# The end of an RWKV-and-attention kernel, its idle products in rounded fp32, and a new order of stages

## The diff under test

In the tail, the value products of pair 6 come before pair 7's transposes on TensorE, and ScalarE copies their result out before pair 7's transposes; the output's transposes go without the carrier copy on VectorE and without ScalarE's copy to SBUF, and VectorE takes the norm's statistics and the normalised values from PSUM. In pro1 each fill is two products of an identity in rounded fp32 (fp32r), which ScalarE copies at the start; TensorE waits for that copy once, before pro1. SCHEDULE, BEFORE, FILL and SLOTS have new orders and numbers. Over all stages FILL counts 57 in pro0 and 83 in pro1 before, 54 and 90 after.

```diff
-SCHEDULE = {(0, 'start'): ['ln1', 'red', 'xhat'], (0, 'a'): ['yh', 'xT'], (0, 'b'): ["Y'"], (0, 'c'): ['V00', 'mixin'], (1, 'a'): ['mix0', 'hrstd', 'mix1'], (1, 'b'): ['attT'], (1, 'c'): ['V01'], (2, 'a'): ['mix2'], (2, 'b'): ['dec1', "YT'", "yst'"], (3, 'a'): ['wo', 'xhat2'], (3, 'b'): ['dec2', 'kr', 'vg'], (3, 'c'): ['x2T', 'V10'], (4, 'a'): ['V11', 'vr0', 'scan0'], (4, 'b'): ["yn'"], (5, 'a'): ['vr1', 'scan1'], (6, 'a'): ['vr2', 'scan2'], (6, 'b'): ['takex'], (7, 'a'): ['vr3', 'scan3', 'kkrr'], (7, 'b'): ["OT'"], (7, 'c'): ['ffn']}
+SCHEDULE = {(0, 'start'): ['ln1', 'red', 'xhat'], (0, 'a'): ['yh', 'xT'], (0, 'b'): ["Y'"], (0, 'c'): ['V00', 'mixin'], (1, 'a'): ['mix0', 'hrstd', 'mix1'], (1, 'b'): ['attT'], (1, 'c'): ['V01'], (2, 'a'): ['mix2'], (2, 'b'): ['dec1', "YT'"], (3, 'a'): ['wo', "yst'", 'xhat2'], (3, 'b'): ['dec2', 'kr', 'vg'], (3, 'c'): ['x2T', "yn'", 'V10'], (4, 'a'): ['vr0', 'scan0'], (4, 'b'): ['vr1', 'V11'], (5, 'a'): ['scan1'], (5, 'b'): ['takex'], (6, 'a'): ['vr2', 'scan2'], (7, 'a'): ['vr3', 'scan3', 'kkrr'], (7, 'b'): ["OT'"], (7, 'c'): ['ffn']}
...
-BEFORE = {'pro0': ['ln1', 'xhat', 'xT', 'mixin', 'mix0', 'mix1', 'mix2', 'takex', 'dec1', 'dec2', 'kr', 'vg', 'vr0', 'scan0', 'vr1', 'vr2', 'scan1', 'vr3', 'scan2', 'scan3'], 'pro1': ['red', 'ln1', 'xhat', 'yh', 'xT', 'mixin', 'mix0', 'hrstd', 'mix1', 'attT', 'mix2', 'dec1', 'wo', 'xhat2', 'dec2', 'kr', 'x2T', 'takex', 'vg', 'vr0', 'scan0', 'vr1', 'scan1', 'kkrr', 'vr2', 'vr3', 'scan2', 'ffn', 'scan3']}
+BEFORE = {'pro0': ['ln1', 'xhat', 'xT', 'mixin', 'mix0', 'takex', 'mix1', 'mix2', 'dec1', 'dec2', 'kr', 'vg', 'vr0', 'scan0', 'vr1', 'vr2', 'scan1', 'scan2', 'vr3', 'scan3'], 'pro1': ['red', 'ln1', 'xhat', 'yh', 'xT', 'mixin', 'mix0', 'hrstd', 'mix1', 'attT', 'mix2', 'dec1', 'wo', 'dec2', 'kr', 'xhat2', 'x2T', 'vg', 'vr0', 'takex', 'scan0', 'vr1', 'scan1', 'kkrr', 'vr2', 'vr3', 'scan2', 'ffn', 'scan3']}
...
-FILL = {('pro0', 'xT'): 9, ('pro0', 'mixin'): 9, ('pro0', 'dec2'): 1, ('pro0', 'vr2'): 5, ('pro1', 'red'): 17, ('pro1', 'vr0'): 4, ('pro0', 'scan1'): 5, ('pro0', 'vr0'): 8, ('pro1', 'mixin'): 11, ('pro1', 'mix1'): 4, ('pro0', 'mix1'): 5, ('pro1', 'xT'): 11, ('pro1', 'scan3'): 10, ('pro1', 'mix0'): 3, ('pro1', 'scan2'): 2, ('pro0', 'ln1'): 1, ('pro0', 'dec1'): 3, ('pro1', 'attT'): 6, ('pro0', 'scan2'): 5, ('pro1', 'scan0'): 2, ('pro0', 'scan3'): 1, ('pro0', 'vr3'): 5, ('pro1', 'ln1'): 2, ('pro1', 'ffn'): 1, ('pro1', 'vr3'): 1, ('pro1', 'dec1'): 3, ('pro1', 'kkrr'): 1, ('pro1', 'mix2'): 2, ('pro1', 'vr2'): 3}
-SLOTS = {'pe': ['scores', 'a', 'project', 'turn', 'b', 'attend', 'c'], 'act': ['exp0', 'qk', 'exp1', 'a', 'b', 'turned', 'norm', 'c', 'attended'], 'dve': ['max0', 'max1', 'a', 'qk', 'b', 'sums', 'turned', 'c'], 'pool': ['a', 'norm', 'c', 'b'], 'pe0': ['attend6', 'turn', 'project', 'start', 'attend7'], 'act0': ['attend6', 'turned', 'qk', 'start', 'attend7'], 'dve0': ['turned', 'start', 'qk']}
+FILL = {('pro0', 'xT'): 9, ('pro0', 'mixin'): 9, ('pro0', 'dec2'): 1, ('pro0', 'vr2'): 5, ('pro1', 'red'): 17, ('pro1', 'vr0'): 7, ('pro0', 'scan1'): 5, ('pro0', 'vr0'): 8, ('pro1', 'mixin'): 9, ('pro1', 'mix1'): 4, ('pro0', 'mix1'): 5, ('pro1', 'xT'): 11, ('pro1', 'scan3'): 12, ('pro1', 'mix0'): 3, ('pro1', 'scan2'): 5, ('pro1', 'attT'): 6, ('pro0', 'scan2'): 3, ('pro1', 'scan0'): 5, ('pro0', 'vr3'): 5, ('pro1', 'ln1'): 1, ('pro1', 'vr3'): 1, ('pro1', 'dec1'): 3, ('pro1', 'kkrr'): 1, ('pro1', 'mix2'): 2, ('pro1', 'vr2'): 3}
+SLOTS = {'pe': ['scores', 'a', 'project', 'turn', 'b', 'attend', 'c'], 'act': ['exp0', 'qk', 'exp1', 'a', 'turned', 'b', 'c', 'attended', 'norm'], 'dve': ['max0', 'max1', 'a', 'qk', 'b', 'sums', 'turned', 'c'], 'pool': ['b', 'a', 'norm', 'c'], 'pe0': ['attend6', 'turn', 'project', 'start', 'attend7'], 'act0': ['turned', 'attend6', 'qk', 'start', 'attend7'], 'dve0': ['turned', 'start', 'qk']}
...
+        ident_r = sb("ident_r", [P, P], F32R)
...
+            act.wait_ge(setup, START_STEPS)
+            act.activation(ident_r[:, :], ident[:, :], ACT.Copy).then_inc(round_s, 1)
...
             def tail():
+                attended("tail", B - 1, NP - 2)
                 turned(B - 1, NP - 1)
-                attended("tail", B - 1, NP - 2)
                 attended("tail", B - 1, NP - 1)
-                stage("tail", B, "YT'")
...
                 dve.tensor_tensor(y_sb[:, :], ps[:, 0:E], zres[:, :], ALU.add).then_inc(free, 1)
+                if section == "tail":
+                    return
                 dve.wait_ge(free, use(section, "Y'", b)[2] + 1)
...
-                bank, _, before = use(section, "YT'", b)
-                dve.wait_ge(scr_free[bank], before + 1)
+                bank, ready, before = use(section, "YT'", b)
+                if section == "tail":
+                    dve.wait_ge(scr_ready, ready)
+                    rows = scr[bank][:, 0:E].rearrange("p (t n) -> p t n", t=ET)
+                else:
+                    dve.wait_ge(scr_free[bank], before + 1)
+                    rows = yn
                 for t in range(ET):
-                    last = dve.bn_stats(st3[:, t, :], yn[:, t, :])
+                    last = dve.bn_stats(st3[:, t, :], rows[:, t, :])
...
+                rows = yn
+                if section == "tail":
+                    rows = scr[use(section, "YT'", b)[0]][:, 0:E].rearrange("p (t n) -> p t n", t=ET)
                 for t in range(ET):
-                    last = dve.tensor_scalar(yn[:, t, :], yn[:, t, :], mv3[:, t, 0:1], rstd3[:, t:t + 1],
+                    last = dve.tensor_scalar(yn[:, t, :], rows[:, t, :], mv3[:, t, 0:1], rstd3[:, t:t + 1],
...
             def tail():
+                attend(False, B - 1, NP - 2)
                 turn_probs(False, B - 1, NP - 1)
-                attend(False, B - 1, NP - 2)
                 output("tail", B, range(NP - 2))
                 attend(False, B - 1, NP - 1)
                 output("tail", B, range(NP - 2, NP))
-                output_to_rows("tail", B)
+                read("tail", B, "Y'")
+                turn(scratch("tail", B, "YT'"), y_sb).then_inc(scr_ready, 1)
                 output_turned("tail", B)
...
-                for _ in range(FILL.get((section, name), 0)):
-                    pe.matmul(o_ps[:, 0:P], ident[:, :], ident[:, :], start=True, stop=True)
+                idle, times = (ident, 1) if section == "pro0" else (ident_r, 2)
+                for _ in range(times * FILL.get((section, name), 0)):
+                    pe.matmul(o_ps[:, 0:P], idle[:, :], idle[:, :], start=True, stop=True)
...
+            pe.wait_ge(round_s, 1)
             for name in BEFORE["pro1"]:
```

More of the change, by code:

```diff
@@ L227, in rwkv_then_attention @@
         in_cst, in_state, in_mix, in_l0a, in_l0b, in_l1a, in_wv0, in_wv1, in_wo1 = (sem(f"in_{n}") for n in ("cst", "state", "mix", "l0a", "l0b", "l1a", "wv0", "wv1", "wo1"))
-        setup = sem("setup")
+        setup, round_s = sem("setup"), sem("round_s")
         scr_ready = sem("scr_ready")
```

## What the kernel has to compute

```python
# layer 0, for each batch
xn = ln(x); sx = token_shift(xn)
xxx = tanh((xn + sx * maa_x) @ maa_w1) @ maa_w2            # five mixes
x5 = xn + sx * (maa_stack + xxx)
w = exp(-exp(time_decay + tanh(x5[1] @ decay_w1) @ decay_w2))
r, k, v = x5[3] @ Wr.T, x5[0] @ Wk.T, x5[2] @ Wv.T;  g = silu(x5[4] @ Wg.T)
out_t = r_t . (u * k_t v_t + s_t);  s_{t+1} = k_t v_t + w_t * s_t    # scan over 128 tokens
x = x + (group_norm(out) * g) @ Wo.T
xn2 = ln(x); ...                                            # channel mixing with ffn_Wk, ffn_Wr, ffn_Wv
z = x + sigmoid(xr @ ffn_Wr.T) * (relu(xk @ ffn_Wk.T) ** 2 @ ffn_Wv.T)
# layer 1: z is [batch, 128, 256], 16 heads of 64, two weight sets for positions 0-127 and 128-255
q, k, v = split(Wqkv @ z + Winj @ u)
prob = softmax((q + r_w_bias)^T k * SCALE)                  # 256 x 256 for each head
y = Wo @ (v prob^T) + bo + z
out = layer_norm(y, over the 128 rows)
```

## Where the time went without the edit

| | |
|---|---|
| median of 3 runs | 568.33 us (567.91 to 568.61) |
| the profiled execution's own time | 568.49 us |
| its span, first to last instruction | 566.8 us |
| mean granted TensorE clock | 0.997 |
| TensorE products (PE) busy | 550.4 us, 97% |
| TensorE weight loads (PEld) busy | 442.3 us, 78% |
| VectorE (DVE) busy | 372.5 us, 66% |
| ScalarE (ACT) busy | 354.3 us, 63% |
| GpSimd (POOL) busy | 209.7 us, 37% |

### Its profile

The page is one execution under the profiler, slowest core; times in us unless marked ns, Lnnn a source line. Parts: engine busy times, 40 slices in busy tenths (PEclk is TensorE's granted clock), DMA queues, the critical chain, the costliest instruction groups (busy, mean ns, idle before and its releaser), DMA issues.

```text
span 566.8 us, 12568 instructions
## 1 busy us (share of the span) xinstructions
PE 550.4 (97%) x4408; PEld 442.3 (78%) x4408; DVE 372.5 (66%) x897; ACT 354.3 (63%) x1090; POOL 209.7 (37%) x239
## 2 busy tenths in 40 slices
PE   8999989999999999999999999999999999999985
PEld 7998868777878778777878779777878777877763
DVE  3556875876768675876768675886768666544552
ACT  1304157874778557874778557874778567856791
POOL 2363462354415362254424362253424252201230
PEclk9999999999999999999999999999999999999998
DMA  6750000000000000000000000000000000000000
GB/s 213 268 235 9 2 2 1 2 20 2 1 2 1 29 0 0 0 28 0 0 0 0 28 0 0 0 27 0 0 0 0 20 0 2 2 10 1 1 11 9
DMA packets 6077, 13.11 MB, mean 23 GB/s; under 512 B 992, under 2 KB 4640, under 8 KB 5280
## 3 DMA queue, kind: packets, MB, share of 16 engines
q1 hardware_dynamic: 6048, 12.72, 6.3%
HBM read 11.67 MB, written 1.05 MB: 22 GB/s over the span
## 4 chain that ended last, share of the span: by engine, by line
PE 91%; DVE 5%; POOL 2%; ACT 1%; issue 1%; POOLq 0%; DVEq 0%; ACTq 0%
PE o_ps L1175 11%; PE qk_ps L1124 10%; PE s_ps L1150 10%; PE t_ps L1163 10%; PE qk_ps L1125 9%; PE scr L1139 9%; PE o_ps L1259 5%; PE scr L999 5%; PE scr L1006 5%; PE scr L1184 4%; PE scr L1074 3%; PE scr L1036 2%; PE scr L1012 1%; PE scr L1081 1%; PE scr L1025 1%; POOL hrstd L443 1%
## 5 line engine op out<-in xcount | busy, mean ns | idle before, releaser
L587 ACT ACTIVATE prob<-s_ps,nmax 128x256 f32<-128x256 f32 x256 | 119.2, 477 | 29.3 <-DVE nmax L851 28.7
L456 POOL TENSOR_TENSOR prob<-prob,rden 128x512 f32<-128x512 f32 x64 | 66.5, 1040 | 133.8 <-DVE rden L859 133.8
L851 DVE TENSOR_REDUCE nmax<-s_ps 128x2 f32<-128x512 f32 x128 | 82.3, 685 | 39.8 <-PE s_ps L1150 39.6
L1124 PE MATMUL qk_ps<-z_sb,wqk_sb 128*128 128x128 f32 x512 | 101.3, 279 | 0.1
L1125 PE MATMUL qk_ps<-u_sb,wqk_sb 128*128 128x128 f32 x512 | 99.0, 275 | 0.0
L1124 PEld LDWEIGHTS qk_ps<-z_sb,wqk_sb 128*128 128x128 f32 x512 | 78.2, 191 | 4.3 <-issue 1.2
L1125 PEld LDWEIGHTS qk_ps<-u_sb,wqk_sb 128*128 128x128 f32 x512 | 77.7, 192 | 0.0
L579 ACT ACTIVATE q_hi<-qk_ps,cst 128x256 fp32r<-128x256 f32 x64 | 30.3, 474 | 73.1 <-PE qk_ps L1125 73.1
L596 ACT ACTIVATE prob<-prob,rden 128x256 f32<-128x256 f32 x128 | 58.8, 517 | 27.3 <-DVE rden L859 26.6
L420 POOL TENSOR_TENSOR chain<-states,kr_sb 128x512 f32<-128x512 f32 x32 | 39.5, 1237 | 96.2 <-DVE states L766 96.2
L1175 PE MATMUL o_ps<-probT,v_sb 128*64 128x256 f32 x512 | 69.4, 392 | 0.0
(11 more groups left out here) (131 smaller groups left out, 1014.4 us busy)
## 6 DMA issues: line engine op xcount, KB each, us to landing
l0w_sb<-in_l0w SPq DMA_DIRECT2D x2, 1024.0 KB, 6.3
wqk_sb<-in_wqkv SPq DMA_DIRECT2D x1, 2048.0 KB, 8.6
wqk_sb<-in_winj SPq DMA_DIRECT2D x1, 2048.0 KB, 12.9
x_sb<-in_x SPq DMA_DIRECT2D x8, 128.0 KB, 2.2
u_in<-in_ctx_in SPq DMA_DIRECT2D x8, 128.0 KB, 2.1
wv_sb<-in_wqkv SPq DMA_DIRECT2D x1, 1024.0 KB, 16.1
wv_sb<-in_winj SPq DMA_DIRECT2D x1, 1024.0 KB, 17.4
out_z<-o_sb SPq DMA_DIRECT2D x8, 128.0 KB, 1.7
```

The costliest lines, as they stand in the source:

```text
L456: pool.tensor_tensor(x, x, r, ALU.mult).then_inc(norm_s[h], 1)
L587: last = act.activation(prob[:, par, h, it, :], s_ps[h][:, it, :], ACT.Exp, bias=nmax[:, par, h, it:it + 1], accum_out=prob_sum[:, par, h, ...
L851: dve.tensor_reduce(nmax[:, p % 2, h, :], s_ps[h][:, :, :], AX.X, ALU.max, negate=True).then_inc(max_s, 1)
L1124: pe.matmul(dst, wqk_sb[:, 0, lt, o], z_sb[:, lt * P:(lt + 1) * P], start=True, stop=False)
```

## Measured

Run time stayed within half a per cent, down by 0.36%.

The changed kernel takes 566.2 us (median of 7 runs, 566.09 to 566.52) against 568.38 us before (7 runs, 567.91 to 568.61): ratio 0.9964, 95% interval 0.9954 to 0.9974, a gain of 2.2 us. The profiled execution took 566.09 us with a span of 564.4 us; the one of before had 566.8.

The account below looks back on a forecast made before the run. TensorE was taken to bound the kernel from about 67 to 548 us, with VectorE and GpSimd setting the opening's pace. Opening and end gains gave 568.3 - 2.0 - 1.1 = 565.2 us, range 562.8 to 567.6.

Parts of the forecast that it names:

- the 2.0 us forecast for the opening: Opening, batches 0 and 1: about 2 us in all, from shorter fill overshoot and the earlier scan 2.
- From about 67 us to 548 us: Loop: TensorE bounds it, idle 0.81 us of 238 in 310:548; products only reordered, so nothing won there.
- The end: 1.1 us.: End: pair 6's value products moved into a wait, and two copies dropped; about 1.1 us won.
- Pair 6's products in the wait for GpSimd: End: value products (1.0 us) move into the 1.46 us wait for GpSimd's normalisation; perhaps 0.5 us counts.
- the two copies left out: End: the carrier copy (0.17 plus gaps) and the copy back to y_sb (0.39) go; 0.6 us.
- The failed step: Opening: 180 single-pass fill products at 0.06 us take about 11 us instead of 18; about 1.2 us from shorter overshoot.
- The second missed size: Opening, batch 0: scan 2 before the fourth key-value product; VectorE's wait goes, GpSimd's last products end about 1 us earlier.
- The way to slower: Opening: shorter fill leaves gaps, TensorE's clock falls; if for some 10 us of work, about 573 us; chance of slower 0.12.

## Review

### Why the prediction came out right in its total and wrong in two of its terms

The kernel went from 568.38 to 566.2 us, 0.9964 of its time (0.9954 to 0.9974); forecast were 565.2 us in a range from 562.8 to 567.6, and faster. The main cause of the gain is the end of the program, 1.11 us, and next the order of ScalarE's work, 0.6 us in the first step; the opening gave 0.2 us. These are times in the traces from a common mark, the start of batch 0's first mix product. The medians show the same two causes with other sizes: with the old end put back the kernel took 566.75 us, 0.55 more, and with ScalarE's old order 567.08, 0.9 more. Rounding the idle products brought nothing. That the total came within 1 us of the forecast is in part luck: of the 2.0 us forecast for the opening 0.2 came, and 0.6 came from a step that the forecast had put at nothing.

- **"From about 67 us to 548 us" TensorE is the limit, so nothing is won there.** Right from the first step's mix product on: TensorE is idle 0.82 us of 236, as before (0.81 of 238), and up to the last batch's pair 5 the two kernels differ by 0.08 us in 471. ScalarE's later normalisation brought no new waits there. Wrong for the first step, where the gain of 0.60 us lies: before, TensorE was busy only 16.78 of the 20 us from 65 to 85 us, and the forecast had read the later stretch alone.
- **The end: 1.1 us.** Right, also in its parts, by the traces. With the tail of before put back into the changed kernel, everything up to pair 5's last value products kept its time and the end came 1.11 us later. Pair 6's products in the wait for GpSimd gave 0.54 us (forecast 0.5) and the output products 0.11; the two copies left out gave 0.60 (forecast 0.6). Reading PSUM in the norm took back 0.14. This gain depends on ScalarE's order as well: with its normalisation ahead of pair 5's copy again, pair 6's products waited 1.68 us and 0.66 us were lost, so the two causes overlap.
- **The failed step: "at an estimated 0.06 us each about 11 us instead of 18. I expect about 1.2 us from shorter overshoot."** This is the fill's shortening by single-pass products of rounded fp32. The size was wrong by a factor of two; no run shows 0.06 us. 34 rounded products take 3.99 us, 0.12 us each. Each comes with a weight load of its own, and 24 weight loads take 2.86 us of the 2.98 us of their products; the 180 of the opening take 20.7 us at 0.115, not 11. An fp32 product is two such records, 0.22 to 0.23 us. With plain fp32 products in place of the pairs the kernel took 566.48 us (566.2 with the pairs), and its first scores came 0.10 us later from the mark. So the overshoot was not shortened by rounding. The Trainium skill, "TensorE: Matmul & The Clock Gate", section "LDWEIGHTS (loading the stationary operand)", puts a weight load at its columns divided by 1.2, in ns; for 128 columns this gives an estimate of 107 ns. The 115 ns from one load to the next agree roughly.
- **The second missed size: with batch 0's scan 2 ahead of the fourth key-value product, "GpSimd's last products end about 1 us earlier".** They ended 0.3 us earlier (23.06 and 22.76 us from the mark). With the order put back, batch 1's stage that waits for these products (yh) and the first scores came 0.29 us later. VectorE saved its 0.40 us wait and GpSimd its 1.17 us of idling ahead of its last two products. But before the change one of GpSimd's last three products took 2.03 us and the others 1.19; after it two took 2.03 and 2.11 us, and so most of the saving went. The long ones are those that ran beside a scan of VectorE for over 1 us. That the scan is what lengthens them is argued from this, not shown by a run of its own. The other 0.22 us by which stage yh came earlier was not tested.
- **What the opening won it partly gave back.** Layer 0's output z was ready 0.50 us earlier, but the fill behind scan 3, in the numbers of the change 24 products, held the first projection 1.02 us beyond that, so the projection started 0.26 us later than before. Only 0.29 us of this reached the first scores, as VectorE's later work hid the rest, and 0.21 us were left. The 2.0 us forecast for the opening were thus 0.2, counted from the mark. Ahead of it up to 0.43 us may have been won by one idle product fewer in front of batch 0's first transposes; no run separates this from the scatter there.
- **Not foreseen: ScalarE's order in the first step.** There the tanh of batch 2's mix input stood behind the normalisation and the copy of the values, and TensorE waited 0.53 us for it. The new order of ScalarE puts the normalisation last and the wait is gone; with the old order put back it returned, and the next mix product came 0.61 us later. With the 0.66 us at the end, the old order made the whole 1.25 us longer from the mark. The new order's 0.6 us in the first step made up for a part of the missing opening.
- **The way to slower, "the shorter fill leaves gaps and TensorE's clock falls", about 573 us.** It did not happen, since the fill was no shorter. With fill that really was half as long (90 products) it did: 571.08 us, with a granted clock of 0.51 from 32 to 52 us behind an idle stretch of 1.93 us. With that stretch filled and the rest still thinned it took 569.61 us, and the clock fell behind the next idle stretch, of 2.52 us. Whether the idle stretches or the thin fill around them lower it stays open. The prediction had thus named as gain and as risk the same event, and had counted the gain as likely; the measured exchange is a loss of 4.9 us.

### What to carry to other kernels

Here the fill products were needed to hold the clock: shortening them was no gain in itself, and thinning them by half cost 4.9 us. Cost a new form of an instruction from its whole record, weight load and product, not from its product's passes alone, and where the trace of before lacks the form, let the nearest pair of records (here a product and a weight load per record) bound it from both sides. In a part in which all engines wait for each other in turn, a wait removed early is often spent again at the next fixed obstacle; and the order of an engine that is only 63% busy can be worth 0.6 us where the busiest one waits for it once.

### What the runs showed of the hardware

- The granted clock fell from 1.00 to 0.5 behind idle stretches of 1.93 and 2.52 us in the opening with thinned fill. It was 0.51 over 32 to 52 us and 0.50 over 40 to 52 us, though TensorE was busy 19.33 us of the 20 and 11.97 of the 12 by its records, and 0.96 over 52 to 60 us in both. Behind the idle 1.56 us in the first step it stayed at 1.00, in every kernel here. In the tail of the changed kernel it was 0.82 from 559.0 to 559.5 us and 0.50 behind that, about 1 us after the transposes had ended (558.34); with scan 2 put back it was still 1.00 after 2.75 us of idling there. So the length of the idle stretch alone does not tell whether the clock falls. The Trainium skill, "TensorE: Matmul & The Clock Gate", section "What's actually happening", says that "the default state is throttled, and activity releases the throttle"; these falls agree with the first half.
- The last two transposes took 0.70 us at a granted clock of 0.50 and 0.45 at 1.00, so the end scatters by 0.25 us from one execution to the next.
- Beside a VectorE scan for over 1 us, GpSimd's 128x512 product took 2.03 to 2.11 us, and otherwise 1.18 to 1.29 (changed kernel). In its opening two of batch 0's products are that long, 2.03 to 2.12 us, in every trace with its order of scans, and one in the two traces with the old order.
- The same code reached batch 0's first mix product at 8.10 to 9.38 us. The first nine idle products took 3.70 to 4.21 us and the next nine 2.17 to 3.03. This scatter of 1.3 us is more than half of what the whole change won, so parts of it can only be told apart from a common mark behind it.
- A rounded 128x128 product and each half of an fp32 one have the same records: weight load 192 ns, product 275 ns in the median, at a distance of 0.115 us.
